# Softmax sums from the exponentials' accumulators, and the next group's transposes at the round's end

### What does this kernel compute?

```python
x = x + _L1_gnn_ref(_layernorm(x), adj, adj, ...)
x = x + _L1_ffn_ref(_layernorm(x), ...)

def _L1_gnn_ref(x, L, adjacency, Wc, bc, g1, be1, Wq, Wk, Wv, Wo, bo, ...):   # H = 4 heads of 32
    xp = jnp.einsum('mn,bnf->bmf', L_norm, x)
    h = jax.nn.relu(_layernorm(xp @ Wc + bc, g1, be1))
    x1 = h + x
    q, k, v = ...                                    # x1 @ Wq, x1 @ Wk, x1 @ Wv, by heads
    scores = jnp.einsum('bhnd,bhmd->bhnm', q, k) / np.sqrt(hd)
    scores = jnp.where(adjacency[None, None] > 0, scores, jnp.float32(-1000000000.0))
    attn = jax.nn.softmax(scores, axis=-1)
    o = jnp.einsum('bhnm,bhmd->bhnd', attn, v).transpose(0, 2, 1, 3).reshape(B, N, D) @ Wo + bo
    x2 = _layernorm(x1 + o, g2, be2)
    m = jax.nn.gelu(x2 @ W1 + b1, approximate=False) @ W2 + b2
    return _layernorm(x2 + m, g3, be3)

def _L1_ffn_ref(x, Wr, W1s, b1s, W2s, b2s, ...):     # 8 experts, the best 2
    shared = gelu(x @ W1s + b1s) @ W2s + b2s
    topw, topi = jax.lax.top_k(jax.nn.softmax(x @ Wr, axis=-1), 2)
    topw = topw / jnp.sum(topw, axis=-1, keepdims=True)
    ...                                              # the routed experts, weighted by topw
```

### Which lines change?

The exponentials also write their sums along the row (`accum_out`, 16 a round, one number per query and head). VectorE takes the reciprocal of these 128 x 16 numbers; TensorE spreads and transposes them to 128 x 512 with as many matmuls as made the sums before, and ScalarE copies the result out of PSUM for the multiplication. The transposes of the normed tile, the rectified copy and the sum into `block_in` are done one round earlier, at the end of the round of s0 instead of the start of that of s1. The shared expert's four products and the transposes of the hidden state use banks 6, 2, 0, 1 and bank 1 in place of 6, 7, 4, 5 and bank 6; the first two of those products open the round, ahead of Wq, Wk and Wv, and the last two stand behind them. The router's exponential is now that of the difference of the two best logits and stands just ahead of the attention's exponentials, with the weights made later (`weigh`); a one-element Gelu stands at the round's end on ScalarE. GpSimd's order within the round (scatters in parts of 3, 3 and 2 rows) and some tiny copies between statistics and moments on VectorE change with it; those lines are left out here.

```diff
 neg_top = sb("neg_top", [P, HEADS, WIDE])
+sums = sb("sums", [P, WIDE, HEADS])
+sums_inv = sb("sums_inv", [P, WIDE, HEADS])
+warm = sb("warm", [P, 1])
 router = sb("router", [P, SLOTS, 12, PAIR, EXPERTS])
...
         for b in range(PAIR):
-            last = V.max(R[3][:, b, :], R[2][:, b, :])
+            last = V.max(R[3][:, b, :], logits[:, b, :])
         last.then_inc(marks("d_top"), 1)
         dve.wait_ge(*done("d_top", s, n))
-        V.tensor_tensor(R[0][:, :, 0], R[3][:, :, 0], R[3][:, :, 1], ALU.add).then_inc(marks("d_den"), 1)
+        V.tensor_tensor(R[0][:, :, 0], R[3][:, :, 1], R[3][:, :, 0], ALU.subtract).then_inc(marks("d_less"), 1)
         for b in range(PAIR):
-            last = V.max_index(best_idx[:, slot, b, :], R[3][:, b, :], R[2][:, b, :])
+            last = V.max_index(best_idx[:, slot, b, :], R[3][:, b, :], logits[:, b, :])
         last.then_inc(marks("d_idx"), 1)
-        dve.wait_ge(*done("d_den", s, n))
-        V.reciprocal(R[0][:, :, 1], R[0][:, :, 0]).then_inc(marks("d_inv"), 1)
-        dve.wait_ge(*done("d_inv", s, n))
-        V.tensor_tensor(routed[:, slot, :, P:P + TOP], R[3][:, :, 0:2], R[0][:, :, 1:2].to_broadcast([P, PAIR, 2]), ALU.mult).then_inc(marks("d_w"), 1)
         dve.wait_ge(*done("d_idx", s, n))
...
+    def weigh(s, n):
...
+        R, logits = router_of(s)
+        dve.wait_ge(*done("d_exp", s, n))
+        V.tensor_scalar(R[0][:, :, 2], R[0][:, :, 1], 1.0, None, ALU.add).then_inc(marks("d_den"), 1)
+        dve.wait_ge(*done("d_den", s, n))
+        V.reciprocal(R[0][:, :, 3], R[0][:, :, 2]).then_inc(marks("d_inv"), 1)
+        dve.wait_ge(*done("d_inv", s, n))
+        V.tensor_copy(routed[:, s % SLOTS, :, P], R[0][:, :, 3])
+        V.tensor_tensor(routed[:, s % SLOTS, :, P + 1], R[0][:, :, 1], R[0][:, :, 3], ALU.mult).then_inc(marks("d_w"), 1)
     def place(s, n):
...
             group_stats(2, squares(block_mid), "c3_stats")
+            dve.wait_ge(*done("c3_stats", s2, n2))
+            carry_wait(1)
+            group_moments(2, "c3_moments")
         if g0:
...
             dve.wait_ge(*done("c_hs_psum", s0, n0))
-        if g2:
-            dve.wait_ge(*done("c3_stats", s2, n2))
-        if g0:
-            V.scalar_tensor_tensor(kept_x(s0), psum[:, 6, :], 0.5, kept_x(s0), ALU.mult, ALU.add).then_inc(marks("c_x2"), 1)
-        if g2:
-            group_moments(2, "c3_moments")
-        if g0:
+            V.scalar_tensor_tensor(kept_x(s0), psum[:, 1, :], 0.5, kept_x(s0), ALU.mult, ALU.add).then_inc(marks("c_x2"), 1)
             dve.wait_ge(*done("c_x2", s0, n0))
             group_stats(0, squares(kept_x(s0)), "c1_stats")
-        if g3:
-            R, logits = router_of(s3)
-            dve.wait_ge(*done("d_logits_psum", s3, n3))
         if g0:
             dve.wait_ge(*done("c1_stats", s0, n0))
-        if g3:
-            V.tensor_reduce(R[0][:, :, 0], logits, AX.X, ALU.max).then_inc(marks("d_max"), 1)
-        if g0:
-            if not g3:
-                carry_wait()
+            carry_wait(2)
             group_moments(0, "c1_moments")
         if g3:
-            dve.wait_ge(*done("d_max", s3, n3))
-            V.tensor_tensor(R[1], logits, R[0][:, :, 0:1].to_broadcast(wide_choice), ALU.subtract).then_inc(marks("d_sub"), 1)
-        if g1:
-            dve.wait_ge(*done("c_relu", s1, n1))
-            dve.wait_ge(*done("c_xnt_psum", s1, n1))
-        if g3:
-            dve.wait_ge(*done("d_exp", s3, n3))
-        if g1:
-            V.tensor_tensor(block_in, block_in, psum[:, 5, :], ALU.add).then_inc(marks("c_x1t"), 1)
-        if g3:
-            if not g1:
-                carry_wait()
+            dve.wait_ge(*done("d_logits_psum", s3, n3))
+            carry_wait(3)
             choose(s3, n3)
...
             dve.wait_ge(*done("c_s_psum", s1, n1))
-            for h in range(HEADS):
+            V.tensor_reduce(neg_top[:, 0, :], squares(psum[:, 0, :]), AX.X, ALU.max, negate=True).then_inc(marks("c_max0"), 1)
+        if g3:
+            weigh(s3, n3)
+        if g1:
+            for h in range(1, HEADS):
                 V.tensor_reduce(neg_top[:, h, :], squares(psum[:, h, :]), AX.X, ALU.max, negate=True).then_inc(marks(f"c_max{h}"), 1)
...
             group_stats(1, squares(conv_out), "c2_stats")
+        if g1:
+            dve.wait_ge(*done("c_exp3", s1, n1))
+            V.reciprocal(sums_inv[:], sums[:]).then_inc(marks("c_inv"), 1)
         if g2:
...
             last.then_inc(marks("c_x3"), 1)
+        if g1:
+            dve.wait_ge(*done("c_o_psum", s1, n1))
+            dve.wait_ge(*done("c_inv_wide", s1, n1))
+            V.tensor_tensor(attended, inv_wide, psum[:, 4, :], ALU.mult).then_inc(marks("c_ot"), 1)
+        if g2:
             dve.wait_ge(*done("c_x3", s2, n2))
             group_stats(4, squares(kept_y(s2)), "c5_stats")
-        if g1:
-            dve.wait_ge(*done("c_o_psum", s1, n1))
-        if g2:
             dve.wait_ge(*done("c5_stats", s2, n2))
-        if g1:
-            V.reciprocal(sums_inv, psum[:, 5, :]).then_inc(marks("c_inv"), 1)
-        if g2:
-            if not g1:
-                carry_wait()
+            carry_wait(6)
             group_moments(4, "c5_moments")
-        if g1:
-            dve.wait_ge(*done("c_inv", s1, n1))
-            V.tensor_tensor(attended, sums_inv, psum[:, 4, :], ALU.mult).then_inc(marks("c_ot"), 1)
         if g0:
...
             normalize(4, squares(kept_y(s2)), routed[:, s2 % SLOTS, :, 0:P], "c_x4n")
+        if g0:
+            dve.wait_ge(*done("c_relu", s0, n0))
+            dve.wait_ge(*done("c_xnt_psum", s0, n0))
+            V.tensor_tensor(block_in, block_in, psum[:, 5, :], ALU.add).then_inc(marks("c_x1t"), 1)
     for s in range(LANES):
...
                 act.wait_ge(*done(f"e_up{c}_psum", s3, n3))
-                A.activation(shared_h[:, c * BANK:(c + 1) * BANK], psum[:, (6, 7, 4, 5)[c], :], ACT.Gelu,
+                A.activation(shared_h[:, c * BANK:(c + 1) * BANK], psum[:, (6, 2, 0, 1)[c], :], ACT.Gelu,
                              bias=up_b[:, 0, c:c + 1]).then_inc(marks(f"e_up{c}"), 1)
...
                     last = A.activation(squares(weights)[:, h * WIDE + b, :], squares(psum[:, h, :])[:, b, :], ACT.Exp,
-                                        bias=neg_top[:, h, b:b + 1])
+                                        bias=neg_top[:, h, b:b + 1], accum_out=sums[:, b, h:h + 1])
                 last.then_inc(marks(f"c_exp{h}"), 1)
-        if g1:
-            act.wait_ge(*done("c_hn_psum", s1, n1))
-            A.activation(block_in, psum[:, 4, :], ACT.Relu, bias=column("be1"), scale=column("g1")).then_inc(marks("c_relu"), 1)
-        if g3:
-            act.wait_ge(*done("d_sub", s3, n3))
-            A.activation(router[:, s3 % SLOTS, 2], router[:, s3 % SLOTS, 1], ACT.Exp).then_inc(marks("d_exp"), 1)
+        def copied(name, to, k):
+            if g1:
+                act.wait_ge(*done(name + "_psum", s1, n1))
+                A.copy(to, psum[:, k, :]).then_inc(marks(name), 1)
...
         shared_up(0)
+        shared_up(1)
+        copied("c_q", queries, 7)
+        copied("c_k", keys, 4)
         if g2:
             normalized(2, s2, n2, squares(block_mid), squares(block_mid), "c_x2n")
-        for c in range(1, FC):
-            shared_up(c)
+        copied("c_v", values, 5)
+        shared_up(2)
+        shared_up(3)
         if g2:
...
             A.activation(mid_columns, psum[:, 6, :], ACT.Identity, bias=column("be2"), scale=column("g2")).then_inc(marks("c_x2t"), 1)
-        if g1:
-            for name, to, k in (("c_q", queries, 7), ("c_k", keys, 4), ("c_v", values, 5)):
-                act.wait_ge(*done(name + "_psum", s1, n1))
-                A.copy(to, psum[:, k, :]).then_inc(marks(name), 1)
         if g2:
...
                 A.activation(widened[:, k * BANK:(k + 1) * BANK], psum[:, 6 + k, :], ACT.Gelu, bias=col_b[:, 5 + k:6 + k]).then_inc(marks(f"c_up{k}"), 1)
+        if g3:
+            act.wait_ge(*done("d_less", s3, n3))
+            A.activation(router[:, s3 % SLOTS, 0, :, 1], router[:, s3 % SLOTS, 0, :, 0], ACT.Exp).then_inc(marks("d_exp"), 1)
         if g0:
...
                 A.copy(weights_t[:, h * BANK:(h + 1) * BANK], psum[:, h, :]).then_inc(marks(f"c_pt{h}"), 1)
+            act.wait_ge(*done("c_inv_psum", s1, n1))
+            A.copy(inv_wide, psum[:, 5, :]).then_inc(marks("c_inv_wide"), 1)
         near, near_n = group_at(j, s, 1)
...
             hidden_of(near, near_n)
+        A.activation(warm[:], ones[:, 0:1], ACT.Gelu)
+        if g0:
+            act.wait_ge(*done("c_hn_psum", s0, n0))
+            A.activation(block_in, psum[:, 4, :], ACT.Relu, bias=column("be1"), scale=column("g1")).then_inc(marks("c_relu"), 1)
         if g2:
             act.wait_ge(*done("c_x4t_psum", s2, n2))
-            A.copy(token_columns, psum[:, 4, :]).then_inc(marks("c_x4t"), 1)
+            A.copy(token_columns, psum[:, 0, :]).then_inc(marks("c_x4t"), 1)
     act.wait_ge(sem("r_kept"), N + STEPS)
...
         def shared_up(c):
```

(122 more changed lines are left out.)

### Where does the old version spend its time?

How to read it: one execution, slowest core, us unless ns; L and a number is a source line. 1 busy time by engine, 2 the same in 40 slices (tenths; PEclk the granted TensorE clock), 3 DMA queues, 4 the chain that set the end, 5 groups by cost and what they waited for, 6 DMA issues and landing times.

```text
span 2426.2 us, 45362 instructions
## 1 busy us (share of the span) xinstructions
PE 1973.7 (81%) x14120; PEld 1498.2 (62%) x14152; DVE 1397.9 (58%) x5535; ACT 1269.5 (52%) x2730; POOL 1045.9 (43%) x1618
## 2 busy tenths in 40 slices
PE   5999766666578888888888888888849999999970
PEld 4777544444466666667667667676637777777750
DVE  4666455555456777576667667666634444444436
ACT  4888544444366556555655655665514444444430
POOL 3666211111134445454444545554435555555550
PEclk9999899999699999899988989999869999999995
DMA  2222410000000111011011101100031222222259
GB/s 58 70 71 72 111 32 0 0 0 0 1 19 28 32 37 32 25 35 36 24 32 37 30 26 36 32 30 26 27 85 58 71 72 75 74 73 70 70 202 404
DMA packets 124112, 134.20 MB, mean 55 GB/s; under 512 B 19393, under 2 KB 101697, under 8 KB 119873
## 3 DMA queue, kind: packets, MB, share of 16 engines
q1 hardware_dynamic: 103152, 94.65, 12.9%
q0 software_dynamic: 17408, 36.21, 4.3%
q10 hardware_dynamic: 3408, 1.48, 0.3%
HBM read 68.51 MB, written 63.77 MB: 55 GB/s over the span
## 4 chain that ended last, share of the span: by engine, by line
PE 53%; DVE 18%; issue 11%; ACT 8%; POOL 4%; DMA 2%; SPq 0%; DVEq 0%; POOLq 0%; ACTq 0%
PE psum L1606 10%; PE psum L1600 10%; PE psum L1272 4%; PE psum L1278 4%; DVE stats L802 3%; PE psum L1371 3%; PE psum L1509 2%; PE psum L1431 2%; PE psum L1554 2%; DMA room<-routed_out 2%; PE psum L1556 2%; POOL rstd L487 2%; ACT room L1168 2%; ACT room L1156 2%; ACT room L1160 2%
## 5 line engine op out<-in xcount | busy, mean ns | idle before, releaser
L607 POOL DMA_INDIRECT routed_out<-room,row_token x288 | 286.5, 995 | 77.2 <-issue 65.9
L1272 PE MATMUL psum<-ident,room 128*128 128x128 f32 x1408 | 215.3, 295 | 88.6 <-ACT room L1168 28.2
L554 POOL DMA_INDIRECT routed_rows<-routed,row_idx x256 | 253.8, 992 | 70.5 <-issue 70.5
L1606 PEld LDWEIGHTS psum<-room 128*128 128x128 f32 x2304 | 265.7, 192 | 17.2 <-issue 17.2
L1606 PE MATMUL psum<-room 128*128 128x128 f32 x2304 | 268.8, 275 | 0.0
L1272 PEld LDWEIGHTS psum<-ident,room 128*128 128x128 f32 x1408 | 176.6, 154 | 143.2 <-ACT room L1168 43.2
L1600 PE MATMUL psum<-room 128*128 128x512 f32 x576 | 254.7, 595 | 0.0
L1263 ACT ACTIVATE room<-psum,room 128x512 f32<-128x512 f32 x288 | 197.9, 687 | 54.6 <-PE psum L1600 54.6
L1371 PEld LDWEIGHTS psum<-room,gate_v 128*128 128x128 f32 x768 | 102.6, 202 | 188.9 <-DVE room L761 187.0
L1073 DVE TENSOR_TENSOR room<-psum,room 128x512 f32<-128x512 f32 x72 | 49.8, 692 | 278.2 <-PE psum L1606 278.2
L1371 PE MATMUL psum<-room,gate_v 128*128 128x128 f32 x768 | 125.8, 303 | 103.5 <-DVE room L761 103.5
(11 more groups left out here) (242 smaller groups left out, 4856.2 us busy)
## 6 DMA issues: line engine op xcount, KB each, us to landing
routed<-routed_rows SPq DMA_DIRECT2D x72, 264.0 KB, 3.2
room<-routed_out SPq DMA_DIRECT2D x16, 1024.0 KB, 17.2
room<-in_x SPq DMA_DIRECT2D x32, 256.0 KB, 3.0
x_scratch<-room SPq DMA_DIRECT2D x32, 256.0 KB, 2.9
room<-x_scratch SPq DMA_DIRECT2D x32, 256.0 KB, 2.9
y_scratch<-room SPq DMA_DIRECT2D x32, 256.0 KB, 2.3
states<-y_scratch SPq DMA_DIRECT2D x8, 1024.0 KB, 15.1
out<-states SPq DMA_DIRECT2D x8, 1024.0 KB, 16.0
```

Of the source, the lines that this page charges most:

```text
L554: pool.indirect_dma_start(routed_dram, bass.IndirectOffsetOnAxis(ap=row_idx[:, s % SLOTS, b, k:k + 1], axis=0), routed[:, s % SLOTS, b, :] ...
L607: pool.indirect_dma_start(parts_dram, bass.IndirectOffsetOnAxis(ap=row_token[:, s, a:a + 1], axis=0), squares(tile(s, 11))[:, a, :], None) ...
L1272: last = T.transpose(squares(out)[:, b, :], src[:, b, :], ident[:])
L1606: last = T.matmul(squares(bank(s, 1))[:, a, :], squares(tile(s, 12 + c))[:, a, :], tile(s, 6)[:, c * P:(c + 1) * P], start=(a == 0 and c = ...
```

### What were the times without the change?

| what | before |
|---|---|
| time, median of 3 runs | 2423.95 us (2422.9 to 2427.23) |
| the profiled execution: its time, its span | 2428.26 us, 2426.2 us |
| busy in the whole span: TensorE, VectorE, ScalarE, GpSimd | 81%, 58%, 52%, 43% |
| one round, from one product with Wq to the next (1199.54 to 1234.52 us) | 34.98 us |
| busy in that round: TensorE, VectorE, ScalarE, GpSimd | 30.47, 24.12, 20.96, 17.37 us |
| mean granted clock of TensorE in that round | 0.90 |

### What was expected?

The prediction took a ring of TensorE, VectorE and ScalarE to bound each of about 31 attention rounds; 7.1 us saved less what comes back left 2.5 us a round, some 76 us, giving 2348 us, range 2275 to 2420 us.

### What happened to the run time?

The kernel now needs 2.5% less time.

| what | before | changed kernel |
|---|---|---|
| median time | 2423.43 us | 2362.38 us (2359.78 to 2365.42, 4 runs) |
| ratio to before, 95% interval | 1 | 0.9751 (0.9724 to 0.9778) |
| the profiled execution: its time, its span | 2428.26 us, 2426.2 us | 2359.78 us, 2357.7 us |

What follows compares the result with a forecast made beforehand.

Steps and rivals of the forecast that it cites:

- The reciprocal: On VectorE in each attention round: the full-width reciprocal, 3.21 us of the chain, shrinks to 128 x 16 numbers, saving 3.1 us.
- TensorE back at full speed behind the wait: Products with Wo: eight pairs at 0.22 instead of 0.43 us save 1.7 us a round, the transposes behind them perhaps 0.8 us.
- The router's exponential and the Gelu load off the way to Wq: On ScalarE ahead of Wq: the exponential (229 ns) and the table load (1283 ns) leave the way, saving 1.5 us a round.
- What comes back: Costs within each attention round: accumulators 2.7 us, the longer ring at its end 0.7 us, mid_columns behind more copies 1.2 us.
- its largest term: On ScalarE ahead of the Wc product: twelve accumulators at 0.23 us each delay the copy releasing it by 2.7 us a round.
- the 1.2 us for columns behind more copies on ScalarE: On ScalarE: mid_columns waits behind more copies, costing about 1.2 us a round.
- the 0.7 us for the longer ring at the round's end: At the round's end: rectified copy, token columns and sum now stand in one ring, costing about 0.7 us more.
- the strongest way to a slower kernel: On ScalarE: sixteen exponentials without overlap take 10.4 instead of 4.4 us, adding 3.3 us a round, about 2450 us; slower: chance 0.13.

### Why the time came out near the forecast, though three of its terms did not

**The main cause.** The kernel became 61 us faster (2423.43 to 2362.38 us) because VectorE no longer takes a reciprocal over 128 x 512 numbers in the middle of every round. (A round is one step of the attention stage, 35.33 us before and 33.55 us after, in which each engine waits for the one before it, in a ring; the ways given below are parts of it, as means over 23 rounds of each trace.) It took 3358 ns, and the one over 128 x 16 takes 236 ns. With the accumulators alone, and the order otherwise as before, the kernel took 2351.22 us; with the new order alone it took 2460.8 us.

**The reciprocal, forecast at 3.1 us a round: right.** The forecast took the reciprocal's length out of the round. The way from the sum with bc (behind the product with Wc) to the attended values went from 8.63 to 4.55 us. Of these 4.08 us, 3.12 are the reciprocal; nearly all the rest is the multiplication standing ahead of the last group's statistics (0.86 us), which come back behind it; this share is read from the trace, as no run has the small reciprocal with the multiplication in its old place. The Trainium skill, in "VectorE: DVE Perf Modes", "First, the fixed hardware budget", says that the reciprocal is an iterative division in the engine. The traces agree in so far as it takes 3358 ns where a sum with the same bank width takes 0.69 us.

**TensorE back at full speed behind the wait, forecast at 2.5 us: this step failed.** The forecast took off the round what TensorE saves when it runs the products with Wo and the transposes behind them at full instead of half speed. The products did go from 441 to 282 ns, and the wait of 3.7 us ahead of them went. But the way that they lie in, from the attended values to the copy of the token columns, grew from 4.92 to 5.84 us: its end is set by VectorE's last normalisation, for which TensorE now waits 1.1 us, not by TensorE's pace. With the accumulators alone, where these products take 282 ns too and VectorE hardly waits for GpSimd (0.9 us in 21 rounds), TensorE waits 1.8 us there and this way takes 5.32 us. Work that finishes sooner ahead of a wait that another engine ends gives nothing.

**The router's exponential and the Gelu load off the way to Wq, forecast at 1.5 us: this step failed too.** The forecast took the whole length of the two off the round, since ScalarE has them ahead of the normed tile that TensorE transposes before Wq. But TensorE has other work meanwhile: in the kernel before it waited for that tile only 1.0 us at a time, in 16 of 20 rounds (1000 to 1700 us: us in total, times, longest us):

```profile
PE psum L1272 <- ACT room L1168: 16.0, 16, 1.3
```

The way from the token columns to Wq did shrink by 3.61 us, but largely because work of TensorE itself moved behind Wq: two products of the shared expert and the transposes of that tile. The way from Wq to the scores grew by 3.93 us: in one round the moved products and transposes take 2.3 us there, and TensorE then waits 1.5 us for the copy of the normed columns, which stands behind more copies on ScalarE. Nor is the early load of the Gelu table worth anything: without it the kernel took 2363.47 us, as the load runs while the Gelu waits for its product anyway. The Trainium skill, in "ScalarE: Activation LUTs", "What ACT_TABLE_LOAD costs", gives about 1283 ns for a load, the same for every set. The traces agree, with 1283 ns for both sets, and show that it can still cost nothing.

**What comes back, forecast at 4.6 us: too much, by its largest term.** The accumulators were priced at 0.23 us each, 2.7 us a round for the twelve that stand ahead of the product with Wc. A read shows as 228 ns in the trace, but overlaps its neighbours: the exponentials follow each other every 0.34 us where they did every 0.25 us, so it costs 0.09 us, twelve of them 1.1 us. The way from the scores to the sum with bc grew by 1.06 us, and with the wait for GpSimd (below) out of the way, leaving the reads out made the kernel 0.96 us a round faster. Of the other terms, the 1.2 us for columns behind more copies on ScalarE is the wait of 1.5 us above; the 0.7 us for the longer ring at the round's end no run shows by itself. The accumulators' price is also why the strongest way to a slower kernel did not come about: it had sixteen exponentials without overlap take 10.4 us, and they took 5.7 us.

**What the forecast did not see.** The scatters of the routed rows now wait for the router's weights, made behind the late exponential, so that in one round GpSimd begins them at 1203.16 us although the row numbers were there at 1200.47 us. The eighth then stands ahead of the inverse deviation of the last norm, VectorE waits 0.5 us a round, TensorE waits with it, and the granted clock falls to half at the start of some rounds, where four passes of the first products take 3.29 us and not 1.96 us. With the last two scatters behind that inverse deviation, and nothing else changed, the kernel took 2328.91 us, 33 us less than the changed kernel and 22 us less than the accumulators alone. The later start as the reason for the queue is read from the trace. The order on GpSimd has a share in it that no run separates: before, all eight scatters stood ahead of the last two inverse deviations of a round, and the change put two of them between these. Only the move of those two was tried, and not on the accumulators alone.

**The sum.** The forecast had 7.1 us gone and 4.6 us back, 2.5 us a round and 2348 us. The traces have 2.06 us over 31 rounds (1085.7 to 1021.8 us), and 2362.38 us was measured. The three ways of the new order, from the attended values to the scores, were forecast at 2.1 us less (2.5 and 1.5 gone, 0.7 and 1.2 back) and became 1.24 us longer, a miss of 3.3 us; 1.6 us less for the accumulators and 1.0 us more off the way to the attended values made up most of it, so that the 23 rounds came out 1.78 us shorter each. So the nearness of the sum is in part luck: it rests on errors that happened to cancel.

### What carries over to other kernels?

In a ring of engines a saving counts where its engine ends the leg, the stretch of the ring between two marks; cut the ring at fixed marks in both traces and compare the legs, as a shorter leg is often paid by the next. A long elementwise operation on the critical engine is best replaced by one on the few numbers that it really depends on, even if another engine then does a little more. When an order is changed, look at the engine that seems idle: here two DMA issues of 1 us each, ahead of a small operation on GpSimd (44% busy) for which VectorE waited, cost 33 us, about as much as the reads of the accumulators (29.7 us).

### What did the runs show of the hardware that was not expected?

- An accumulator read is an instruction of its own on ScalarE, 190 to 300 ns long in the trace, but adds only 0.09 us to the spacing of the exponentials; 512 of them cost 29.7 us, once the wait for GpSimd no longer hid their price.
- A shorter program can be slower: without those reads the changed kernel took 2383.61 us against 2362.38 us, with a mean granted clock of 0.93 against 0.97 between 1000 and 1600 us. TensorE's wait ahead of the transposes of the last norm was 1.9 us a time there, against 1.1 us; with two of GpSimd's scatters in each round moved behind the inverse deviation on which that wait hung, the same kernel took 2299.17 us.
- Rounds of the changed kernel in which the granted clock stays at its full level take 31.2 to 31.9 us, and those with a stretch at half clock 33.4 to 33.6 us (leaving out every fourth round, which is longer); the wait of TensorE ahead of the last norm's transposes was 0.97 to 1.18 us in four rounds, two of either kind. What decides between the two is left open.
- Every fourth round, where the engines' loops start over, takes 3 to 5 us longer, before and after. In one of the changed kernel (1247.1 to 1284.3 us) TensorE stood for 2.90 us ahead of the round's first product and waited for nothing that the profile shows; what it was is left open.
